# LayerNorm's inverse root as Ln and Exp on ScalarE, and the copy of the transposes moved from VectorE to ScalarE

**Profiler page.** How to read it: one execution, slowest core, us unless ns; L and a number is a source line. 1 busy time by engine, 2 the same in 40 slices (tenths; PEclk the granted TensorE clock), 3 DMA queues, 4 the chain that set the end, 5 groups by cost and what they waited for, 6 DMA issues and landing times.

```text
span 1607.4 us, 16415 instructions; the slowest of 8 cores (1594.5 to 1607.4 us)
## 1 busy us (share of the span) xinstructions
PE 880.0 (55%) x4288; PEld 363.1 (23%) x4288; DVE 706.8 (44%) x1028; ACT 331.5 (21%) x503; POOL 253.0 (16%) x159
## 2 busy tenths in 40 slices
PE   1222165775675675967474473582672773764613
PEld 0111132332232232412122121131231231221201
DVE  2453623323323323127446457356265275374473
ACT  1222111211221222323013022131130130130100
POOL 2000000000000000103304205115015023033042
PEclk9999997977977987979778787796796796797757
DMA  5334221121121021300030120210300300200101
GB/s 117 66 66 79 39 79 31 49 79 43 37 79 56 24 80 63 122 27 1 0 131 1 53 79 1 82 50 1 131 1 0 131 1 0 105 1 2 51 0 53
DMA packets 21653, 80.75 MB, mean 50 GB/s; under 512 B 2112, under 2 KB 2112, under 8 KB 19520
## 3 DMA queue, kind: packets, MB, share of 16 engines
q1 hardware_dynamic: 11904, 54.53, 10.5%
q0 software_dynamic: 9664, 25.18, 6.1%
HBM read 62.92 MB, written 25.17 MB: 55 GB/s over the span
## 4 chain that ended last, share of the span: by engine, by line
DVE 35%; PE 31%; issue 10%; PEldq 6%; POOLq 5%; DVEq 4%; DMA 3%; ACT 3%; PEld 2%; POOL 0%; ACTq 0%
PE mmA L578 8%; PE mmB L578 7%; PEldq L1100 5%; POOLq L1100 5%; DVE zbc L914 5%; PE mmA L842 3%; DVE qfm L824 3%; PE mmB L842 3%; DMA wstage<-wqkv 2%; DVE y_q L940 2%; DVE y_q L960 2%; DVE amx L921 2%; DVE ln_tm L512 2%; DVE bn L478 1%; DVE c_q L955 1%
## 5 line engine op out<-in xcount | busy, mean ns | idle before, releaser
L1044 PE MATMUL mmA<-wdT,xdT 128*128 128x512 bf16 x256 | 79.6, 467 | 213.5 <-DVEq L1100 174.2
L971 POOL TENSOR_TENSOR w_q<-y_q,c_q 128x1024 f32<-128x1024 f32 x32 | 74.9, 2339 | 517.1 <-DVEq L1100 517.1
L614 DVE CAST vtm<-mmB 128x512 bf16<-128x512 f32 x64 | 44.3, 692 | 248.5 <-PE mmB L578 248.5
L578 PE MATMUL mmA<-wkvT,lnT 128*128 128x512 bf16 x512 | 133.1, 407 | 4.2 <-issue 4.2
L374 PE MATMUL stg_ps<-ident,wstage 128*128 128x128 bf16 x320 | 40.5, 306 | 155.4 <-DVEq L1100 70.9
L578 PE MATMUL mmB<-wkvT,lnT 128*128 128x512 bf16 x512 | 123.8, 385 | 0.0
L1030 ACT ACTIVATE xdT<-stg_ps 128x1024 bf16<-128x1024 bf16 x32 | 32.8, 1024 | 369.9 <-PEq L1100 368.2
L538 PE MATMUL stg_ps<-ident,ln_tm 128*128 128x128 bf16 x256 | 32.4, 305 | 133.7 <-DVEq L1100 133.7
L594 ACT ACTIVATE sqs<-mmA 128x512 f32<-128x512 f32 x64 | 38.2, 597 | 298.5 <-PE mmA L578 298.5
L842 PE MATMUL mmA<-wpT,attsb 128*128 128x512 bf16 x256 | 73.6, 439 | 26.7 <-DVEq L1100 13.3
L1044 PEld LDWEIGHTS mmA<-wdT,xdT 128*128 128x128 bf16 x256 | 26.3, 111 | 252.2 <-issue 237.3
(11 more groups left out here) (117 smaller groups left out, 1342.8 us busy)
## 6 DMA issues: line engine op xcount, KB each, us to landing
x_st<-x SPq DMA_DIRECT2D x16, 2048.0 KB, 10.9
out<-x_st POOLq DMA_DIRECT2D x8, 2048.0 KB, 7.7
lnt_scratch<-lnT SPq DMA_DIRECT2D x8, 1024.0 KB, 5.3
lnT<-lnt_scratch SPq DMA_DIRECT2D x8, 1024.0 KB, 11.8
wstage<-wqkv POOLq DMA_DIRECT2D x12, 512.0 KB, 8.0
sqs<-wffn SPq DMA_DIRECT2D x8, 512.0 KB, 4.0
wstage<-wproj POOLq DMA_DIRECT2D x4, 512.0 KB, 6.7
sel_all<-ones64r POOLq DMA_DIRECT2D x16, 0.1 KB, 4.7
```

The lines of the kernel that those rows point to most:

```text
L578: r = te.matmul(bank[:], lnT_sl[:, c * 512 + t * 128:c * 512 + (t + 1) * 128], wkvT[:, c * 2048 + ob * 512:c * 2048 + (ob + 1) * 512], sta ...
L614: return lambda v: v.tensor_copy(vtm_ap[:, (ob - 2) * 512:(ob - 1) * 512], bank[:])
L971: return lambda g: g.tensor_tensor(wb, yb, cb, ALU.add)
L1044: te.matmul(bank[:], xdT[:, c * 512 + tb * 128:c * 512 + (tb + 1) * 128], wdT[:, c * 1024 + ocb * 512:c * 1024 + (ocb + 1) * 512], start=( ...
```

**Old kernel.**

| | before |
|---|---|
| median of 3 runs | 1612.08 us |
| the profiled execution | 1609.09 us |
| its span on the slowest core (core 7) | 1607.4 us |
| spans of the eight cores | 1594.5 to 1607.4 us |
| PE (TensorE) busy | 880.0 us, 55% |
| DVE (VectorE) busy | 706.8 us, 44% |
| ACT (ScalarE) busy | 331.5 us, 21% |
| POOL (GpSimd) busy | 253.0 us, 16% |
| share of the chain that ended last: DVE, PE, issue, ACT | 35%, 31%, 10%, 3% |

**Computes.**

```python
x = x + attn(layernorm(x))          # eps = 1e-5, no scale or shift
x = x + ffn(layernorm(x))

def layernorm(x):
    return (x - mean(x)) / sqrt(var(x) + 1e-5)

def attn(x):                        # 16 heads of 64
    q, k, v = split(x @ W_qkv.T)
    q = exp(-0.5 * q**2);  k = exp(-0.5 * k**2)
    kv = sum_n k_n v_n^T;  k_sum = sum_n k_n          # over all tokens
    z = 1 / (q . k_sum + 1e-6)
    return (q @ kv * z) @ W_proj.T + b_proj

def ffn(x):                         # rows in blocks of 32, rounded to a 6-bit grid
    return mx_quantize(x) @ mx_quantize(weight).T + bias
```

**Modification.** In both passes the inverse root of the variance is taken on ScalarE as Exp(-0.5 * Ln(var + 1e-5)), in place of VectorE's add, ScalarE's Sqrt and VectorE's reciprocal. VectorE's normalisation waits for that result directly; in the second pass that wait moves from `p2_attproj` into `p2_attproj_B`. In the first pass the copy of the transposes out of PSUM moves from VectorE's list to ScalarE's. A constant of 1e-5 is added.

```diff
@@ first pass @@
-            S.add("vector", mk_ag())
-            S.add("vector", lambda v: v.drain())
-
-            def mk_ve(t=t):
-                return lambda v: v.tensor_scalar(
-                    ve_s[:, t:t + 1], mv_s[:, 2 * t + 1:2 * t + 2], 1e-5, None, ALU.add)
-            S.add("vector", mk_ve(), inc=bnv)
+            S.add("vector", mk_ag(), inc=bnv)
+
+            def mk_ln(t=t):
+                return lambda s: s.activation(sqv_s[:, t:t + 1],
+                                              mv_s[:, 2 * t + 1:2 * t + 2],
+                                              AF.Ln, bias=1e-5)
+            S.add("scalar", mk_ln(), waits=[(bnv, bnv.n)])
+            S.add("scalar", lambda s: s.drain())
 
             def mk_sq(t=t):
-                return lambda s: s.activation(sqv_s[:, t:t + 1], ve_s[:, t:t + 1], AF.Sqrt)
-            S.add("scalar", mk_sq(), waits=[(bnv, bnv.n)], inc=sqc)
+                return lambda s: s.activation(rstd_s[:, t:t + 1], sqv_s[:, t:t + 1],
+                                              AF.Exp, scale=-0.5)
+            S.add("scalar", mk_sq(), inc=sqc)
...
-            def mk_rc(t=t):
-                return lambda v: v.reciprocal(rstd_s[:, t:t + 1], sqv_s[:, t:t + 1])
-            S.add("vector", mk_rc(), waits=[(sqc, 4 * st + t + 1)])
-            S.add("vector", lambda v: v.drain())
-            nws = B[lntmk].wr_waits()
+            nws = [(sqc, 4 * st + t + 1)] + B[lntmk].wr_waits()
...
             def mk_le(dst=dst, src=src):
-                return lambda v: v.tensor_copy(dst, src)
-            S.add("vector", mk_le(), waits=ews, inc=lnev)
+                return lambda s: s.activation(dst, src, AF.Copy, bias=0.0)
+            S.add("scalar", mk_le(), waits=ews, inc=lnev)
@@ second pass, p2_attproj: Ln and Exp as above @@
...
-            def mk_rc2(tq_=tq_):
-                return lambda v: v.reciprocal(rstd_s[:, tq_:tq_ + 1], sqv_s[:, tq_:tq_ + 1])
-            S.add("vector", mk_rc2(), waits=[(sq2, sq2.n)])
-            S.add("vector", lambda v: v.drain())
+            S.add("scalar", mk_sq2(), inc=sq2)
+            ctx["sq2_at"][tb] = sq2.n
@@ second pass, p2_attproj_B @@
-            S.add("vector", mk_n2(), waits=fws)
+            S.add("vector", mk_n2(), waits=fws + [(sq2, ctx["sq2_at"][tb])])
```

More of the change, by code:

```diff
@@ L160, in build_nc @@
     eps6 = sbt("eps6", [128, 1], F32)
+    eps5 = sbt("eps5", [128, 1], F32)
     mv_s = sbt("mv_s", [128, 8 * 2], F32)
@@ L175, in build_nc @@
     nc.const_aps.register(F32, 1e-6, eps6[:])
+    nc.const_aps.register(F32, 1e-5, eps5[:])
     S = Sched()
@@ L241, in build_nc @@
     S.add("vector", dve_memset(eps6[:], 1e-6), inc=cst)
+    S.add("vector", dve_memset(eps5[:], 1e-5), inc=cst)
     S.add("vector", dve_memset(K_all[:], 0.0), inc=cst)
@@ L711, in p2_front @@
         p2ctx[st] = {"p": p, "xk": xk, "x_sl": x_sl, "qf_sl": qf_sl, "XC": XC,
-                     "qnq_at": {}}
+                     "qnq_at": {}, "sq2_at": {}}
         for oc in range(8):
@@ L877, in mk_ag2, with mk_ln2 @@
                 return lambda v: v.bn_aggr(mv_s[:, 2 * tq_:2 * tq_ + 2], bn6[:])
-            S.add("vector", mk_ag2())
-            S.add("vector", lambda v: v.drain())
[L881 to L884, removed]
-            def mk_sq2(tq_=tq_):
-                return lambda s: s.activation(sqv_s[:, tq_:tq_ + 1], ve_s[:, tq_:tq_ + 1], AF.Sqrt)
-            S.add("scalar", mk_sq2(), waits=[(bnv2, bnv2.n)], inc=sq2)
-            def mk_rc2(tq_=tq_):
-                return lambda v: v.reciprocal(rstd_s[:, tq_:tq_ + 1], sqv_s[:, tq_:tq_ + 1])
-            S.add("vector", mk_rc2(), waits=[(sq2, sq2.n)])
-            S.add("vector", lambda v: v.drain())
+            S.add("vector", mk_ag2(), inc=bnv2)
+            def mk_ln2(tq_=tq_):
+                return lambda s: s.activation(sqv_s[:, tq_:tq_ + 1],
+                                              mv_s[:, 2 * tq_ + 1:2 * tq_ + 2],
+                                              AF.Ln, bias=1e-5)
+            S.add("scalar", mk_ln2(), waits=[(bnv2, bnv2.n)])
+            S.add("scalar", lambda s: s.drain())
+            def mk_sq2(tq_=tq_):
+                return lambda s: s.activation(rstd_s[:, tq_:tq_ + 1], sqv_s[:, tq_:tq_ + 1],
+                                              AF.Exp, scale=-0.5)
+            S.add("scalar", mk_sq2(), inc=sq2)
+            ctx["sq2_at"][tb] = sq2.n
     def p2_attproj_B(st):
```

**Estimate beforehand.** It took serial hand-overs between engines, not any engine's busy time, to bound both places changed: 68 us from the first pass plus 20 from the second, 1612 - 88 = about 1524 us, range 1500 to 1560.

**After the run.** The edit saved 5.2% of the run time.

The changed kernel takes 1525.64 us (median), the one before 1609.18 us in the same runs: a ratio of 0.948, 95% interval 0.9469 to 0.9491. The profiled execution after the change has a span of 1523.6 us on its slowest core.

What follows compares the result with a forecast made beforehand.

Steps and rivals of the forecast that it cites:

- The first pass: First pass over x, statistics to first K/V matmul: about 8.5 us saved a slab, 68 us in all.
- The tile cadence: First pass, normalisation to transposes to copy: 3.6 us a tile becomes about 1.4, set by ScalarE's 1.02 us copy plus hand-over.
- The add that VectorE no longer does in the statistics: First pass, VectorE's statistics: dropping this instruction saves about 0.3 us a tile.
- the slower copy costs nothing: First pass, transposes copied out on ScalarE: the longer copy adds no time, since ScalarE is otherwise idle there.
- The second pass: VectorE no longer waits for the square root: about 2.5 us saved a slab, 20 us in all.
- the table load goes: Second pass, ScalarE's square root: a 1.28 us load on the chain disappears.
- the tail shrinks: Second pass, last residual add to next normalisation: 3.4 us falls by about 1.1 us.
- The strongest way to no change: Ln and Exp alternate tables, eight 1.28 us loads a slab and pass, copies 6 us later: about 1585 us; within 2%: 0.06.

**Why the prediction was right.**

It forecast 1524 us in a range of 1500 to 1560, by the right mechanism; 1525.64 was measured. That forecast and time lie 1.6 us apart is partly luck: the gain was forecast at 88 us, from a time before of 1612, and came out at 83.2 (1608.45 - 1525.22).

- The main cause. In the first pass VectorE's list had the copy of tile t's transposes ahead of the normalisation of tile t+1, so normalisation, transposes and copy ran one after the other, 3.6 us a tile, while TensorE idled. Taking the copy out of that place let them overlap. With the copy alone moved to ScalarE, the kernel before fell from 1608.08 to 1550.62 us, by 57.5 us, where the full change gave 83.2; with the copy put back and all else kept, the changed kernel rose from 1525.22 to 1574.15. It is the place in the list that counts far more than the engine: with the copy left on VectorE but listed behind the next tile's normalisation, the kernel took 1533.04 us, which keeps 41.1 of those 48.9 us.
- The first pass was forecast to give 68 us, at 8.5 us a slab; it gave 63.9 (476.9 to 413.0 us). The stretch from a slab's first statistics to its first K/V matmul became 7.6 us shorter (61.1 us in eight slabs); K/V matmuls that were busy for 2.5 us less give most of the remaining 2.8, which was not forecast. The tile cadence was put at 1.4 us, set by ScalarE's copy; it was 1.56 us, and TensorE set it: eight transposes took 1.01 us, at a granted clock of 0.50, and 0.55 us passed before it started the next, while ScalarE, whose copy took 1.02 us, stood idle for 0.54 us until the transposes were there. The add that VectorE no longer does in the statistics was put at 0.3 us a tile, 1.2 a slab; from first statistics to the step that begins the first normalisation pass 7.19 us instead of 7.96, which is 0.8.
- Most of the 63.9 us is the copy's, not all: the inverse root gave 13.9 us of the first pass with the copy on VectorE (476.9 - 463.0), and 12.1 with the copy on ScalarE (425.1 - 413.0).
- That the slower copy costs nothing held: 1.02 us on ScalarE against 0.69 on VectorE, and still the shorter time, since TensorE's next transposes go into the other bank, and the first K/V matmul followed the last transposes by 0.55 us while the last copy was still running (260.44 to 261.46; the matmul began at 260.87).
- The second pass was forecast to give 20 us, because VectorE no longer waits for the square root: the table load goes and the tail shrinks. It gave 19.4. The load as such cost nothing, only VectorE's wait for its result did: with a Sqrt that nobody reads put back, so that both loads ran again in every slab, the kernel took 1524.15 us, no more than without. TensorE's idle time ahead of the projection that VectorE ended fell from 13.3 us to none. The tail shrank by 0.73 us a slab, not 1.1. How much of this is the wait for ScalarE, and how much VectorE's own add and reciprocal, which went with it, no run separates. The size is less sure than it looks: with the copy already on ScalarE the inverse root shortened this stretch by 12.1 us (928.4 - 916.3), with the copy on VectorE by 22.2 (935.7 - 913.5).
- The strongest way to no change, Ln and Exp switching tables, didn't come about: one table load is left in the whole kernel. Its price of 1585 us does not follow from its own figure: 6 us a slab in eight slabs are 48 us, and 1524 + 48 is 1572, or 1592 if the second pass's 20 us were lost too.
- The parts are not quite additive: the copy alone gives 57.5 us, the inverse root alone 33.9 (1608.08 - 1574.15), together 91.4, against 83.2 for both. In the profiled executions nearly all of the surplus lies behind the first pass: there the copy alone gives 7.3 us, the inverse root alone 22.2, and both together only 19.4; why the copy alone gives anything there, where its code was that of before, is left open.

**What to carry to other kernels.**

Where an engine's list holds, ahead of its next useful step, an operation that waits for another engine, the whole loop can turn serial although buffers for overlap are there, as here with two buffers and two banks. Look for the chain that goes A, B, A, B with the buffers idle, and first reorder the list; another engine for the waiting step was a second, smaller gain here (7.8 us after 41.1). A long operation on an idle engine, like the table loads here, cost what somebody waited for it, not what it took: find the first reader of its result before counting it.

**What the runs showed of the hardware.**

A change of ScalarE's table cost no more than the load itself. In the changed kernel with a Sqrt put ahead of the first tile's Ln in every slab of the second pass, Sqrt started at 874.85, when the load begun at 873.56 had taken 1.28 us; the second load began at 875.06, as Sqrt ended, and Ln followed at 876.35. The Trainium skill ("ScalarE: Activation LUTs", section "What ACT_TABLE_LOAD costs") gives about 1283 ns for the load and about 1380 ns for a drain with it, some 2.66 us for each switch. The first figure agrees with the trace; the second is not in these rows, where two switches and two activations end 2.99 us after the first load began. Here the measurement decides. Only the second of the two switches tells of a drain behind work, since ScalarE had been idle for 9.58 us before the first.

TensorE's granted clock fell to the lower of its two levels in the gap ahead of a slab's transposes. In the slab followed after the change it was 0.50 (1.2 GHz) from the first transposes at 254.60, behind 7.45 us of idle time, until 264.44, and 1.00 from 266.30 on; in the kernel before, behind 8.59 us of idle time, it was 0.50 from 263.50 to 276.18. Eight K/V matmuls took 3.57 us at the lower level and 1.73 at the upper.
